# Moving the W2 Hadamard chunks of a fused transformer block to earlier places in five instruction streams

## The diff under test

The second chunk of a batch is transposed after key tile 2 instead of after the last key tile, and its Hadamard matmuls run after value tile 1 instead of 2. The third chunk is transposed after value tile 2 instead of in the query loop, and its matmuls run after query tile 1, ahead of the key-value products. ScalarE's and VectorE's pieces of both move accordingly. SyncE loads the second chunk of a batch at the batch's start, ahead of the store of the first chunk, instead of during the output projection before. At the end of the attention stage VectorE takes W2's low half (`weight2_raw_lo`) before attention tile 1 instead of after it, adds the residual before each attention tile instead of after it, and gives three semaphore releases after the second normalisation instead of before the second statistics.

```diff
--- before.py
+++ after.py
@@ -292,7 +292,7 @@
                 use(pj_at, ("v", b, t))
                 if t >= 1 and b >= 1:
                     use_split(("a", b - 1, t), dve_at)
-                if t == 2 and b >= 1:
+                if t == 1 and b >= 1:
                     use_chunk(chunk_at(b, 1))
             for t in range(TT):
                 use(pj_at, ("q", b, t))
@@ -473,6 +473,7 @@
             sp.dma_start(g_dram, gr[:, :, :]).then_inc(st_g, 16)
             for b in range(NB):
                 if b >= 1:
+                    load_chunk(chunk_at(b, 1))
                     store_chunk(chunk_at(b, 0))
                 if b >= 2:
                     load_ga(b)
@@ -500,7 +501,6 @@
                 if b + 2 < NB:
                     load_xa(b + 2)
                 if b == 0:
-                    load_chunk(chunk_at(1, 1))
                     sp.wait_ge(wmx_used, 4)
                     sp.wait_ge(col_ps, 1)
                     sp.wait_ge(st_g, 16)
@@ -511,8 +511,6 @@
                         store_x1(b - 1, t)
                     if t >= 1:
                         load_xt(b, t - 1)
-                    if t == 2 and 1 <= b < NB - 1:
-                        load_chunk(chunk_at(b + 1, 1))
                 load_xt(b, TT - 1)
             sp.wait_ge(xob_ready, NB * TT)
             sp.dma_start(gb_bc[:, :, :], g_dram[:, 1, :].partition_broadcast(P)).then_inc(ld_gb, 16)
@@ -751,11 +749,11 @@
                     pe.wait_ge(had_step, 14)
                 for t in range(2):
                     project_tile("q", b, t)
+                if b >= 1 and chunk_at(b, 2) is not None:
+                    hadamard(chunk_at(b, 2))
                 key_values(b)
                 for t in range(2, TT):
                     project_tile("q", b, t)
-                if b >= 1 and chunk_at(b, 2) is not None:
-                    hadamard(chunk_at(b, 2))
                 for t in range(TT):
                     if b >= 1:
                         project_tile("o", b - 1, t)
@@ -960,6 +958,8 @@
                         weight_to_hi(VW, t)
                     if t == 0 and b >= 1:
                         chunk_out(chunk_at(b, 0))
+                    if t == 3 and b >= 1:
+                        chunk_to_hi(chunk_at(b, 1))
                     if t >= 1:
                         to_hi(("k", b, t - 1))
                 if b >= 1:
@@ -969,8 +969,6 @@
                         to_hi(("a", b - 1, t))
                     if t == 0:
                         to_hi(("k", b, TT - 1))
-                    if t == 1 and b >= 1:
-                        chunk_to_hi(chunk_at(b, 1))
                     if b == 0 and t == 2:
                         act.wait_ge(wmx_used, 1)
                         mod_to_rows(zb, 0)
@@ -980,20 +978,20 @@
                     if b == 0:
                         for kt in range(2 * t, min(2 * t + 2, KT)):
                             weight_to_hi(QW, kt)
-                    if t == 2 and b >= 1:
+                    if t == 1 and b >= 1:
                         chunk_out(chunk_at(b, 1))
-                for t in range(TT):
+                    if t == 3 and b >= 1 and chunk_at(b, 2) is not None:
+                        chunk_to_hi(chunk_at(b, 2))
+                for t in range(TT):
+                    if t == 2 and b >= 1 and chunk_at(b, 2) is not None:
+                        chunk_out(chunk_at(b, 2))
                     feature_exp(("q", b, t))
                     if t >= 1:
                         to_hi(("q", b, t - 1))
-                    if t == 2 and b >= 1 and chunk_at(b, 2) is not None:
-                        chunk_to_hi(chunk_at(b, 2))
                     if t == 2:
                         act.wait_ge(st_ready, KT * (b + 1))
                         nc.scalar.activation(st_hi[:, :], st32[:, :], ACT.Copy).then_inc(st_hi_done, 1)
                 to_hi(("q", b, TT - 1))
-                if b >= 1 and chunk_at(b, 2) is not None:
-                    chunk_out(chunk_at(b, 2))
                 if b + 1 < NB:
                     modulate("h", b + 1, range(2))
                     if b == 0:
@@ -1289,13 +1287,15 @@
                         modulation(3, ab[:, KT * NB:], 1.0)
                     if b >= 1 and t == 1:
                         inverse_lo(b - 1)
+                    if b >= 1 and t == 2:
+                        chunk_transpose(chunk_at(b, 1))
                 if b == 0:
                     weight_to_lo(VW, TT - 1)
                 else:
                     attention(b - 1, 0)
                 feature(("k", b, TT - 1))
                 if b >= 1:
-                    chunk_transpose(chunk_at(b, 1))
+                    chunk_to_lo(chunk_at(b, 1))
                 for t in range(TT):
                     value_lo(b, t)
                     if b == 0:
@@ -1304,8 +1304,8 @@
                     else:
                         if t < TT - 1:
                             attention(b - 1, t + 1)
-                    if t == 1 and b >= 1:
-                        chunk_to_lo(chunk_at(b, 1))
+                    if t == 2 and b >= 1 and chunk_at(b, 2) is not None:
+                        chunk_transpose(chunk_at(b, 2))
                     if t == 3 and b == 0:
                         dve.wait_ge(g_ps, 1)
                         gate(0, kv_bank[0][0:NB, :], 0)
@@ -1315,20 +1315,18 @@
                     if t >= 1:
                         feature(("q", b, t - 1))
                     if t == 0:
+                        if b >= 1 and chunk_at(b, 2) is not None:
+                            chunk_to_lo(chunk_at(b, 2))
                         statistics(n, ln_src)
                     if t == 1:
                         mean_variance(n)
                     if t == 2:
-                        if b >= 1 and chunk_at(b, 2) is not None:
-                            chunk_transpose(chunk_at(b, 2))
                         key_value_state(b)
                         for u in range(TT):
                             normalise(n, u, ln_src, ln_src)
                     if t == 3:
                         dve.wait_ge(st_hi_done, b + 1)
                         nc.vector.tensor_tensor(st_lo[:, :], st32[:, :], st_hi[:, :].bitcast(F32), ALU.subtract).then_inc(st_split, 1)
-                        if b >= 1 and chunk_at(b, 2) is not None:
-                            chunk_to_lo(chunk_at(b, 2))
                 feature(("q", b, TT - 1))
                 if b == 1:
                     dve.wait_ge(st_g, 16)
@@ -1355,16 +1353,13 @@
                             attention(b, 0)
                     if t == 3 and b < NB - 1:
                         chunk_to_lo(chunk_at(b + 1, 0))
+                    if t == 3 and b == NB - 1:
+                        weight2_raw_lo(0)
             for g in range(1, KT):
-                attention(NB - 1, g)
-                if g == 1:
-                    weight2_raw_lo(0)
                 if g < 3:
                     add_residual(dve, NB - 2, g + 1)
+                attention(NB - 1, g)
             weight2_to_lo(0, f2_first)
-            dve.sem_inc(up_used, 1)
-            dve.sem_inc(contrib, TT)
-            dve.sem_inc(hid_lo, 1)
             second_statistics(1)
             dve.wait_ge(f_hi, 1)
             nc.vector.tensor_tensor(f1_lo[0][:, :, :], ftr[:, :, :], f1_hi[0][:, :, :].bitcast(F32), ALU.subtract).then_inc(f_lo, 1)
@@ -1376,6 +1371,10 @@
                     add_residual(dve, NB - 1, t - 1)
             add_residual(dve, NB - 1, TT - 1)
             second_normalise(1)
+
+            dve.sem_inc(up_used, 1)
+            dve.sem_inc(contrib, TT)
+            dve.sem_inc(hid_lo, 1)
 
             def contribution(g, b):
                 last = isinstance(g, int) and g == NG - 1 and b == NB - 1
```

## The computation

```python
mod = (silu(c) @ wmod).reshape(4, 6, 1, 512)          # sa, ca, ga, sb, cb, gb
ga, gb = (sign(g) * max(|g|, 0.25) for g in (ga, gb))
h = layernorm(x) * (1 + ca) + sa
q, k, v = (h @ w.T + b for each)                      # 16 heads of 32
qp, kp = elu(q) + 1, elu(k) + 1
kv = einsum('bhsd,bhse->bhde', kp, v)
z = einsum('bhsd,bhd->bhs', qp, kp.sum(axis=2))
x = x + ga * ((einsum(qp, kv) / (z + 1e-6)) @ o_w.T + o_b)
h = layernorm(x) * (1 + cb) + sb
hidden = fwht(silu(h @ W1.T) * (h @ W3.T))            # normalised, length 2048
x = x + gb * (hidden @ W2.T)
```

## The kernel as it stood

| quantity | value |
|---|---|
| profiled execution, time | 862.31 us |
| its span | 860.6 us |
| PE busy | 812.6 us (94%) |
| DVE, ACT, POOL busy | 421.9, 282.9, 372.5 us |
| PE busy, granted clock in 110 to 140 us | 24.07 of 30 us, 0.96 |
| in 140 to 170 us | 30.00 of 30 us, 0.93 |
| in 170 to 200 us | 28.66 of 30 us, 1.00 |
| in 200 to 230 us | 26.00 of 30 us, 0.94 |
| in 230 to 260 us | 28.44 of 30 us, 1.00 |
| in 290 to 320 us | 25.36 of 30 us, 0.89 |

### One profiled run, no edit

One profiled execution on the slowest core, in us unless ns is written; L12 is line 12 of the kernel. 1 busy time (PEld: TensorE's weight loads), 2 busy tenths in 40 slices (PEclk: granted clock), 3 DMA queues, 4 the chain that ended last, 5 costly groups with the idle time before them and its releaser, 6 DMA issues.

```text
span 860.6 us, 10704 instructions
## 1 busy us (share of the span) xinstructions
PE 812.6 (94%) x3609; PEld 649.4 (75%) x3609; DVE 421.9 (49%) x651; ACT 282.9 (33%) x453; POOL 372.5 (43%) x289
## 2 busy tenths in 40 slices
PE   6896998998999899999999999999999999999997
PEld 3773676776778578778888888888888888888885
DVE  4877455656667746534434334334434434443333
ACT  3546545455456334422212212122112112211111
POOL 4346224734745755655325424522532542442232
PEclk8999998999999999999999999999999999999999
DMA  8854411621454245111101101100200200000112
GB/s 238 179 134 151 119 50 49 195 62 50 139 123 142 97 155 129 23 39 24 26 25 23 27 26 19 30 24 10 39 11 18 44 0 24 0 0 1 49 53 94
DMA packets 134907, 56.86 MB, mean 66 GB/s; under 512 B 113484, under 2 KB 115536, under 8 KB 134872
## 3 DMA queue, kind: packets, MB, share of 16 engines
q1 hardware_dynamic: 134872, 56.42, 25.2%
HBM read 43.79 MB, written 12.60 MB: 66 GB/s over the span
## 4 chain that ended last, share of the span: by engine, by line
PE 81%; DVE 7%; ACT 4%; issue 3%; POOL 2%; DMA 2%; SPq 1%; POOLq 0%; DVEq 0%; ACTq 0%
PE bank L545 25%; PE bank L546 25%; PE bank L547 25%; PE bank L585 1%; PE bank L648 1%; DVE c_tr L1122 1%; DVE c_lo L1127 1%; DMA w_hadamard_scratch<-c_tr 1%; PE bank L676 1%; PE bank L661 1%; DMA wm<-in_L_wmod_dram 1%; ACT val L853 1%; DVE val L1149 1%; POOL h_lo L1477 1%; POOL f_lo L1461 1%
## 5 line engine op out<-in xcount | busy, mean ns | idle before, releaser
L378 POOL TENSOR_TENSOR x1res<-x1res,ot 128x512 f32<-128x512 f32 x126 | 163.1, 1295 | 204.4 <-DVE ot L1388 193.9
L545 PE MATMUL bank<-h_hi,f_hi 128*128 128x512 f32 x512 | 202.0, 395 | 2.1 <-POOL h_lo L1477 1.4
L547 PE MATMUL bank<-h_hi,f_lo 128*128 128x512 f32 x512 | 201.4, 393 | 0.0
L546 PE MATMUL bank<-h_lo,f_hi 128*128 128x512 f32 x512 | 201.4, 393 | 0.0
L1388 DVE TENSOR_TENSOR ot<-bank,gb_bc 128x512 f32<-128x512 f32 x128 | 87.9, 691 | 97.2 <-POOL x1res L378 59.9
L1402 DVE TENSOR_TENSOR hid<-bank,gate 128x512 f32<-128x512 f32 x64 | 44.2, 691 | 169.5 <-PE bank L547 166.0
L1030 ACT ACTIVATE gate<-bank 128x512 f32<-128x512 f32 x64 | 38.2, 597 | 235.8 <-PE bank L547 235.8
L545 PEld LDWEIGHTS bank<-h_hi,f_hi 128*128 128x128 f32 x512 | 96.5, 188 | 24.9 <-POOL h_lo L1477 2.2
L547 PEld LDWEIGHTS bank<-h_hi,f_lo 128*128 128x128 f32 x512 | 96.5, 189 | 21.8
L546 PEld LDWEIGHTS bank<-h_lo,f_hi 128*128 128x128 f32 x512 | 96.6, 189 | 21.6
L1035 ACT ACTIVATE hd_hi<-hid 128x512 fp32r<-128x512 f32 x64 | 40.5, 632 | 188.4 <-DVE hid L1402 188.4
(11 more groups left out here) (166 smaller groups left out, 1191.5 us busy)
## 6 DMA issues: line engine op xcount, KB each, us to landing
fraw<-in_L_ffn_W_dram SPq DMA_DIRECT2D x256, 32.0 KB, 1.9
wmx<-in_L_wmod_dram SPq DMA_DIRECT2D x4, 1024.0 KB, 5.1
c_raw<-in_L_ffn_W_dram SPq DMA_DIRECT2D x32, 128.0 KB, 2.9
xt<-_attn_hidden_states_dram SPq DMA_DIRECT2D x16, 256.0 KB, 2.9
w_hadamard_scratch<-c_tr SPq DMA_DIRECT2D x8, 512.0 KB, 4.2
x_scratch<-xt SPq DMA_DIRECT2D x16, 256.0 KB, 2.4
f2raw<-w_hadamard_scratch SPq DMA_DIRECT2D x8, 512.0 KB, 3.6
x1res<-x_scratch SPq DMA_DIRECT2D x4, 1024.0 KB, 7.4
```

Source lines behind the costliest of these rows:

```text
L378: eng.tensor_tensor(xr, xr, ot[:, t % 2, :], ALU.add).then_inc(added, 1)
L545: nc.tensor.matmul(o, l_hi, r_hi, start=first, stop=False)
L546: nc.tensor.matmul(o, l_hi, r_lo, start=False, stop=False)
L547: return nc.tensor.matmul(o, l_lo, r_hi, start=False, stop=last)
```

## On the chip

Run time went up by 0.83%.

The changed kernel took 870.7 us (median of four runs, 869.21 to 871.89) against 863.39 us for the kernel before in the same rounds: a ratio of 1.0083, 95% interval 1.0063 to 1.0101. It is 7.3 us slower. The profiled execution has a span of 870.0 us against 860.6 us. Of these 9.4 us, 2.4 us are there already at the first chunk's matmuls in batch 1 (87.87 against 85.48 us), ahead of any compute instruction that was moved; the granted clock was 0.95 in 40 to 75 us of this execution and 1.00 in 40 to 73 us of the one before. The other 7.0 us arise where the change acts.

The account below looks back on a forecast made before the run. It took TensorE as almost always busy in the attention stage; 5 + 5 + 13.5 + 3.5 less 17 gave 10 us slower, a little less if later waits absorb some. It predicted 871 us, 859 to 881 in 8 of 10 cases.

Parts of the forecast that it names:

- What was to be had: Attention stage, TensorE: five waits for W2's low half, 12.8 us, plus about 4 us at the lower clock; up to 17 us.
- Batch 1: Store lands about 109.4 us, so the modulation releases TensorE at about 113, not 102.08: 11 us, plus some 2.5 us lower clock.
- Batches 2 and 3: VectorE's second-chunk transpose waits for the store in the key loop, bringing tiles late to TensorE: 5 us on each batch.
- The end of the stage: End of attention: three releases move behind the second normalisation and attention tiles behind W2's low half; 3.5 us in the sum.
- The up-projection: End of attention: the first up-projection, hidden before the wait ending at 314.07 us, starts after it; about 3 us.
- W2's low half ahead of attention tile 1: End of attention: attention tiles one or two come behind W2's low half, adding under 1 us.
- The sum: Whole kernel: 5 + 5 + 13.5 + 3.5 less 17, 10 us slower; chance of slower 0.78.
- later waits that absorb some of it: Whole kernel: later waits may absorb some of the sum, making it a little less than 10 us slower.
- The way to the other side: Stores land early enough and TensorE's queue absorbs VectorE's delay, keeping most of 17 us: 853 us; chance of faster 0.14.

## Review

### Why the prediction was right, and the term that was too large

The prediction was 871 us, and 870.7 us were measured, 7.3 us above the kernel before. The main cause is the one it named, and it is shown: VectorE's transpose of the second chunk of W2 was moved into the loop over the key tiles, ahead of the landing of the store that has to free its buffer. So VectorE stood 12.8 us in batch 1 and 4.1 and 4.2 us in batches 2 and 3, and TensorE behind it. With the store of batch 1 alone issued earlier the kernel took 860.4 us. With that, with the transformed chunk written to another buffer so that no transpose waits for a store, and with the loads of the second chunks of batches 2 and 3 in their old place, it took 848.5 us, all compute in the changed places. The stores, with the order of loads and stores and the lower clock behind the waits, cost 22.2 us, and the rest of the change earns 14.4 us.

- **What was to be had: up to 17 us,** 12.8 us of TensorE's waits for the second and third chunks and 4 us of lower clock. The order of size is right. Putting the third chunk's move back alone cost 13.0 us, against 8.0 us for its two waits and 4 us of lower clock behind them. The second chunk's own waits, 4.8 us, were small in comparison, and it was for these that the transpose went into the key loop.
- **Batch 1: 11 us of wait and 2.5 us of lower clock.** The wait was right. TensorE's wait for the modulation of the second norm, which stands behind the transpose in VectorE's program, rose from 1.7 to 13.1 us, and the early store alone shortened the batch by 13.0 us. The clock's part was smaller: the eight matmuls behind the wait took 3.5 us (115.85 to 119.36) instead of the 1.8 us that eight take at the full level. The load of a chunk issued ahead of the store (2.05 us) pushed it back from what would have been about 102.8 to 104.86 us, as foreseen.
- **Batches 2 and 3: 5 us each,** less what their old waits gave back. TensorE's new waits in batch 2 are 1.1, 2.8 and 0.9 us, 4.8 us together. Set against the old waits and their lower clock, the forecast for batch 2 is 5 less 1.3, 4.0 and 1.5 us, or 1.8 us faster; measured from the first chunk's matmuls in one batch to those in the next, it is 1.5 us faster. For batch 3 the forecast is 5 less 1.6, 3.4 us slower; its trace shows 3.1 us.
- **The end of the stage: 3.5 us.** This is the term that was mis-sized. The two profiled executions differ by 0.6 us from the last attention on, and with the end alone put back the kernel took 871.5 us, no faster. But that trace has 60.3 us for the stretch against 62.3 us in the changed kernel, so the end costs about 2 us. Both of its parts were sized wrongly. The up-projection of 2.9 us was to start after the normalisation and to add its whole length. In the trace it is released as the normalisation is issued, and runs while VectorE works on `xh`: the transposes of `xh` on TensorE begin 1.1 us after VectorE is done (324.07 to 325.14) instead of at once (314.02 to 314.07). W2's low half ahead of attention tile 1 was to add under 1 us. With the residual that stands ahead of that tile too, it brought TensorE a wait of 2.81 us with 5.3 us at the lower level behind it, and took away later waits of 0.8, 1.7 and 0.3 us; up to the feed-forward stage that makes 22.5 us instead of 21.2. In the kernel before:

```profile
312.10 1.92 DVE L1086 TENSOR_SCALAR xh<-x1res,mv,rstd 128x512 f32<-128x512 f32 x4
...
314.92 0.66 PE L545 MATMUL bank<-h_hi,f_hi 128*128 128x512 f32 x1
```

In the changed kernel:

```profile
298.06 0.80 PE L623 MATMUL bank<-inv_r,spread_r 128*128 128x512 f32 x1 [2.81 <-DVE val L1171]
...
322.15 1.92 DVE L1084 TENSOR_SCALAR xh<-x1res,mv,rstd 128x512 f32<-128x512 f32 x4
...
322.24 0.50 PE L543 MATMUL bank<-h_hi,f_hi 128*128 128x512 f32 x1 [2.85 <-DVEq L1375]
...
325.14 1.03 PE L583 MATMUL bank<-ident,xh 128*128 128x128 f32 x8
```

The 0.6 us are so few because nine matmuls of the kernel before took 3.7 us (314.92 to 318.65) instead of 2.1, at the lower level, in this execution. With the end put back, the same matmuls behind the same wait of 2.07 us ran at the full level.

- **The sum: 10 us slower; 7.3 us measured.** The end was put 1.5 to 3 us too high, which is most of the difference; the rest is no larger than what two executions differ by. The prediction of 871 us had taken about 2 us off its sum for later waits that absorb some of it. No run singles such waits out, so that it came within 1 us is in part luck.
- **The way to the other side** was that the stores land in time, for 853 us. That is what the run in which no transpose waits for a store shows to be possible, at 848.5 us. In this kernel they don't: the store of batch 1 lands at 112.4 us, and VectorE is free at 99.6.

Left open: why the 2 us of the end don't show in the times, beyond what executions differ by, and how the 8 to 12 us of batches 2 and 3 divide between the shared buffer and the order of load and store on SyncE.

### What to carry to other kernels

Before an instruction that waits for a store moves earlier in its engine's program, read from the trace when that store is issued and when it lands, and what stands behind the instruction in the same program: everything behind it is delayed with it, here the 0.17 us modulation that held TensorE for 13 us. A wait that costs little in its old place (VectorE waited 2.3 us for the store in the kernel before, and TensorE then 1.9 us for that chunk) can cost the critical engine its whole length in the new one. When such a move gains in one place and loses in another, look for what can be parted: here a store moved ahead of an unrelated wait in one queue turned a loss of 0.8% into a gain of 0.3%, and writing the result to another buffer, with two loads back in their old place, made it a gain of 1.7%.

### What the runs showed of the hardware

In these traces a longer wait wasn't followed by a longer stretch at the lower clock. After 13.06 us of idle time TensorE ran at the lower level, 1.2 GHz, from 115.85 until 119.36 us, 3.5 us; after a wait of 4.0 us in the kernel before, from 138.76 until 144.4 us, 5.7 us, and after the next one of 4.0 us from 205.79 until 209.3 us, 3.5 us. In the changed kernel:

```profile
116.41 0.63 PE L543 MATMUL bank<-qp_hi,st_hi 128*128 128x512 f32 x1
...
118.97 0.55 PE L543 MATMUL bank<-w_hi,h_hi 128*128 128x512 f32 x1
119.36 0.40 PE L544 MATMUL bank<-w_lo,h_hi 128*128 128x512 f32 x1
```

Waits of 2.8 us brought the lower level in some executions and not in others. With the early store alone, the matmul behind such a wait at 239.28 us took 0.80 us, and the granted clock of batches 2 and 3 is 0.97; in the changed kernel the matmul behind the wait of 2.81 us at 253.76 us took 0.50 us, and the clock there is 1.00. With only the end of the stage put back, in a program that is the same up to there, it took 0.80 us, and the clock of batch 3 is 0.95. The ten executions with the early store alone spread over 6.5 us (856.82 to 863.32), and the fastest of them has the highest mean granted clock, 0.988, the two slowest 0.979; the four executions of the run without these waits spread over 1.5 us. The Trainium skill, in "TensorE: Matmul & The Clock Gate", section "Wait — 56ns, not 53.3ns?", puts the starts of matmuls of 512 columns 426.7 ns apart at the lower level and 215.7 ns at the full one. This trace agrees on the first, with 0.43 us; for the second it has 0.23 us, and that is the figure which holds for this kernel.
